# Cross-attention plus mixture of experts on one core: the attention loop's operations in another order on all four engines

## The chip, the cores and the metric

The kernel runs on one core of a Trainium2 chip. The metric is the device time of one execution in microseconds (us). Before the change it is 2391.66 us, the median of 3 runs from 2379.28 to 2403.35 us.

The engines are named as the profile names them: PE (TensorE; its weight loads are listed apart as PEld), DVE (VectorE), ACT (ScalarE), POOL (GpSimd) and SP (SyncE, which here only issues DMAs). Each executes its own instructions in the order in which they were issued and waits for the others at semaphores.

## The reference, cut to what matters

For 32 batches of 256 tokens of width 256, the kernel computes two attention directions with 8 heads of width 64 between the layer-normed x and a context, mixes them with a factor alpha, projects back and adds the result to x; then a mixture of 16 experts of which each token uses 4.

```python
xn = layernorm(x)
q1, k1, v1 = (split_heads(xn @ W) for W in (Wq1, Wk1, Wv1))
q2, k2, v2 = (split_heads(ctx @ W) for W in (Wq2, Wk2, Wv2))
out1 = softmax(q2 @ k1.T * SCALE) @ v1
out2 = softmax(q1 @ k2.T * SCALE) @ v2
x = x + merge_heads(out1 * alpha + out2 * (1 - alpha)) @ Wout + bout
h = layernorm(x)
probs = softmax(h @ gate_w.T)                     # 16 experts
w, idx = top_k(probs, 4); w = w / sum(w)
x = x + sum_k w[k] * (silu(h @ w1[idx[k]]) * (h @ w3[idx[k]])) @ w2[idx[k]]
```

## The kernel before, in words

The kernel has three stages. In the attention stage a loop goes over the 32 batches (`stage_a`). Each of the four computing engines has a function `iteration` that lists its operations for one turn, and the order in it is the order of execution. The expert stage goes over groups of 256 routed rows, and a last stage adds the expert rows up. The change touches the attention stage and the first loads alone.

One turn with batch b as `cur` and batch b-1 as `prev` does the following.

- **Projections.** `project(b, n)` for n = 0 to 11 fills one bank of the matmul memory with half of one of the six projections; matrices are split into a high and a low part, so a product takes three passes. ACT copies the high part out (`proj_evac`, or `value_evac` for the values), and DVE subtracts it from the bank to get the low part (`proj_rest`, not needed for values). n = 0, 1, 2, 3 are queries and keys of the context, 4, 5 its values; 6 to 11 are keys, queries and values of x.
- **Steps.** A batch has 8 steps u, one for each pair of heads and direction. `scores(b, u)` fills two banks; DVE takes row maxima (`row_max`, line 803); ACT takes four exponentials (`exps`, 584); DVE the reciprocals of the sums (`normalise`, 810); POOL multiplies by them in four instructions (`normalise`, 489); PE transposes the probabilities (`probs_t`, 1070); ACT and DVE each copy half out (`probsT_out`, 572 and 709); PE multiplies with the values (`attend`, 1084); after two steps ACT copies the result (`attn_evac`).
- **The rest of a batch.** `out_project` (1102); DVE adds the residual (`x_mid`, 856), takes the statistics of the second layer norm, POOL the power (`rsqrt`, 476), DVE applies them (724, to tile `routed`); PE transposes (995), and `logits` gives the router's scores. The router runs on DVE in five pieces (`read_logits`, `router_top`, `router_onehot`, `router_chosen`, `route`), with `places` on PE between the last two; then POOL sends the batch's rows to their experts in eight indirect DMAs (`send`, 481).
- **Next batch.** SP loads the next context rows and x; PE transposes the context (`context_t`), ACT and DVE split it (646, 814); x is layer-normed, transposed and split (608, 850).

Before the change the steps 0 to 4 and half of 5 are finished in the turn of their own batch; the last `attend`s and `probs_t`s are mixed with projections 0 to 3 of the next turn. Then come the transposed x, `out_project` and projections 4 to 7 in a block, and the transposed second norm. Steps 0 and 1 with projections 8 to 11 follow, and then steps 2 to 7 in a regular order: scores of u, `attend` of u-3, `probs_t` of u-2. On DVE the layer norm of x stands early in the turn as one piece, with its wait for POOL's `rsqrt` inside; on POOL that `rsqrt` stands behind the multiplications of steps 6 and 7 and two of the eight sends of the batch before:

```python
                    for u in range(STEPS):
                        normalise(b, u)
                        if prev and u >= STEPS - 2:
                            ...
                            send(u - (STEPS - 2))
```

All eight banks of the matmul memory are used in the turn: four for scores (`p_s`), two for transposed probabilities (`p_pt`), one for `attend` (`p_av`), one for the rest (`p_x`). Projections borrow them (`proj_bank`), and the waits at the head of `project` and `scores` say when a bank or an operand is free.

## Time and profile before

| what | value |
|---|---|
| median of 3 runs | 2391.66 us |
| the profiled execution's own time | 2381.53 us |
| its span, first to last instruction | 2379.7 us |
| busy share of the span: PE, DVE, ACT, POOL | 83%, 60%, 52%, 51% |
| first projection of batch 1, of batch 31 | 65.86 us, 1584.59 us |
| granted TensorE clock, mean | 0.951 |

A busy share is the time in which the engine has an instruction in work. Matmuls are pipelined: the next starts while the last one's modelled end is still ahead, so PE can show busy time in a short stall. Rows of a timeline give start, duration, engine, line, operation, and in square brackets the idle time of the engine before it with the instruction that ended it.

### The profile page before, as it was taken

Reading aid. Unit: us, or ns where it says so; the run is one execution under the profiler, and the core shown is the slowest. Engines: PE = TensorE matmul, PEld = TensorE weight load, DVE = VectorE, ACT = ScalarE, POOL = GpSimd, SP = SyncE. Lnnn points to the kernel's source line nnn. Section 1 sums busy time; section 2 is a strip of 40 time slices with the busy share of each in tenths; the row PEclk is TensorE's granted clock in tenths of the full one; section 3 lists DMA queues with packets and bytes.
Section 4 is the critical chain, followed back from the end, with each engine's and each line's share of the span. In section 5 each row is a group of like instructions: output and inputs, shape, how many; then the busy total and the mean of one; then the engine's idle time right before and its main releaser. Section 6 shows DMA issues by size and latency. Waiting matters only on the chain.

```text
span 2379.7 us, 53464 instructions
## 1 busy us (share of the span) xinstructions
PE 1984.3 (83%) x15778; PEld 1661.2 (70%) x15779; DVE 1421.8 (60%) x3205; ACT 1245.0 (52%) x3605; POOL 1225.4 (51%) x1683
## 2 busy tenths in 40 slices
PE   6999999999999999999999999996388888888200
PEld 5777777777777777777777777775377787777200
DVE  4665666666666666666666666655454545545576
ACT  5755566655666555666555666554144444444100
POOL 2465556665555655565655556554255555555200
PEclk9999999999999999999999999998699999999755
DMA  4411100011100111000111000113754445554698
GB/s 153 121 39 51 36 31 31 33 40 48 34 31 31 33 51 40 31 31 31 40 49 36 31 31 33 44 38 109 160 150 147 145 146 147 150 146 142 243 346 309
DMA packets 158596, 210.54 MB, mean 88 GB/s; under 512 B 24273, under 2 KB 131425, under 8 KB 158562
## 3 DMA queue, kind: packets, MB, share of 16 engines
q1 hardware_dynamic: 119394, 127.75, 18.7%
q0 software_dynamic: 26112, 71.86, 8.4%
q10 hardware_dynamic: 13056, 10.50, 1.6%
q8 instruction: 18, 0.29, 0.1%
q14 instruction: 16, 0.13, 0.0%
HBM read 113.02 MB, written 97.03 MB: 88 GB/s over the span
## 4 chain that ended last, share of the span: by engine, by line
POOL 34%; issue 34%; PE 16%; DMA 6%; DVE 3%; another core or an unknown queue 3%; ACT 2%; SPq 2%; POOLq 1%; ACTq 0%; DVEq 0%
POOL probs L489 21%; POOL x_rows L481 10%; PE p_gu L1219 8%; PE p_y L1237 3%; DMA z<-mid_rows 3%; DMA out_dram<-z 2%; PE p_xt L1208 2%; POOL x_res L503 2%; PE p_at L1229 1%; POOL rstd L476 1%; DVE xgT_lo L957 1%; ACT xgT_hi L679 1%; SPq L370 1%; DVE z L969 1%
## 5 line engine op out<-in xcount | busy, mean ns | idle before, releaser
L489 POOL TENSOR_TENSOR probs<-probs,inv 128x256 f32<-128x256 f32 x1024 | 597.9, 617 | 518.4 <-DVE inv L810 517.4
L584 ACT ACTIVATE probs<-p_s,nmx 128x256 f32<-128x256 f32 x1024 | 476.9, 493 | 106.6 <-DVE inv L810 55.3
L525 POOL DMA_INDIRECT y_rows<-y_out,xg x288 | 277.1, 962 | 271.8 <-ACT y_out L674 203.3
L803 DVE TENSOR_REDUCE nmx<-p_s 128x4 f32<-128x1024 f32 x256 | 312.4, 1220 | 26.8 <-PE p_s L1054 26.0
L1084 PE MATMUL p_av<-probsT,val 128*64 128x256 f32 x2048 | 277.5, 389 | 27.5 <-DVE probsT L709 20.6
L481 POOL DMA_INDIRECT x_rows<-routed,slot_i x256 | 259.6, 1014 | 79.2 <-issue 68.7
L1070 PE MATMUL p_pt<-ident,probs 128*128 128x128 f32 x2048 | 290.5, 280 | 11.8 <-ACT val L554 9.4
L1070 PEld LDWEIGHTS p_pt<-ident,probs 128*128 128x128 f32 x2048 | 219.5, 141 | 106.2 <-issue 63.1
L1006 PE MATMUL p_s<-rowsT_hi,wp_hi 128*128 128x256 f32 x896 | 268.8, 300 | 12.2 <-DVE rowsT_lo L814 8.5
L1006 PE MATMUL p_s<-rowsT_lo,wp_hi 128*128 128x256 f32 x896 | 253.9, 283 | 0.0
L1006 PE MATMUL p_s<-rowsT_hi,wp_lo 128*128 128x256 f32 x896 | 253.6, 283 | 0.0
L1219 PE MATMUL p_gu<-wgu_hi,xgT_hi 128*128 x576 | 176.3, 306 | 69.4 <-DVE xgT_lo L957 38.5
L584 ACT ACTIVATION_READ_ACCUMULATOR probs<-p_s,nmx 128x1 f32 x1024 | 229.1, 224 | 0.0
L957 DVE TENSOR_TENSOR xgT_lo<-p_xt,xgT_hi 128x512 fp32r<-128x512 f32 x144 | 99.0, 687 | 189.4 <-ACT xgT_hi L679 182.9
L709 DVE COPY probsT<-p_pt 128x512 f32<-128x512 f32 x256 | 174.8, 683 | 56.0 <-PE p_pt L1070 53.0
L1084 PEld LDWEIGHTS p_av<-probsT,val 128*64 128x64 f32 x2048 | 139.0, 136 | 95.3 <-issue 46.0
L1006 PEld LDWEIGHTS p_s<-rowsT_hi,wp_hi 128*128 128x128 f32 x896 | 171.4, 191 | 37.8 <-issue 29.4
L1054 PE MATMUL p_s<-kT_hi,qT_hi 64*128 64x256 f32 x1024 | 170.9, 330 | 20.1 <-DVE qT_lo L826 20.1
L572 ACT COPY probsT<-p_pt 128x512 f32<-128x512 f32 x256 | 155.6, 608 | 49.6 <-PE p_pt L1070 48.6
L1006 PEld LDWEIGHTS p_s<-rowsT_lo,wp_hi 128*128 128x128 f32 x896 | 171.9, 192 | 1.2
L1219 PEld LDWEIGHTS p_gu<-wgu_hi,xgT_hi 128*128 128x128 f32 x576 | 110.0, 191 | 88.6 <-issue 88.0
L1006 PEld LDWEIGHTS p_s<-rowsT_hi,wp_lo 128*128 128x128 f32 x896 | 171.7, 192 | 0.0
(175 smaller groups left out, 4637.7 us busy)
## 6 DMA issues: line engine op xcount, KB each, us to landing
xg<-x_rows SPq DMA_DIRECT2D x144, 257.0 KB
y_in<-y_rows SPq DMA_DIRECT2D x32, 1024.0 KB, 6.3
rows<-in_ctx_dram SPq DMA_DIRECT2D x32, 256.0 KB
x_in<-in_x_dram SPq DMA_DIRECT2D x32, 256.0 KB, 2.7
mid_rows<-x_mid SPq DMA_DIRECT2D x32, 256.0 KB
z<-mid_rows SPq DMA_DIRECT2D x32, 256.0 KB, 7.6
out_dram<-z ACTq DMA_DIRECT2D x32, 256.0 KB, 6.1
y_rows<-y_out,xg POOLq DMA_INDIRECT x288
```

Of the source, the lines that this page charges most:

```text
L481: pool.indirect_dma_start(x_rows, bass.IndirectOffsetOnAxis(ap=slot_i[:, t, k:k + 1], axis=0), routed[:, t, k, :], None).then_inc(rows_sen ...
L489: pool.tensor_tensor(pr[:, h, t, :], pr[:, h, t, :], rc[:, g:g + 1].to_broadcast([P, S]), ALU.mult).then_inc(normed_p, 1)
L525: pool.indirect_dma_start(y_rows, bass.IndirectOffsetOnAxis(ap=xg[r][:, i, D:D + 1].bitcast(I32), axis=0), y_out[r % 4][:, i, :], None).th ...
L572: act.copy(flat(probsT[:, 0, :, :]), p_pt[:, 0, :]).then_inc(pt_out_a, 1)
L584: act.activation(probs[u % 2][:, h, t, :], p_s[:, 2 * (u % 2) + h, t * S:(t + 1) * S], ACT.Exp, bias=nmx[u % 2][:, g:g + 1], accum_out=sum ...
L709: dve.tensor_copy(flat(probsT[:, 1, :, :]), p_pt[:, 1, :]).then_inc(pt_out_b, 1)
L803: dve.tensor_reduce(nmx[i][:, :], p_s[:, 2 * i:2 * i + 2, :].rearrange("p h (t k) -> p (h t) k", t=ST), AX.X, ALU.max, negate=True).then_i ...
L1006: mm = pe.matmul(proj_bank(n)[:, j * S:(j + 1) * S], wp[a][:, w, k, c:c + P], rowsT[w // 3][r][:, k, :], start=(i == 0), stop=(i == 5))
L1054: mm = pe.matmul(p_s[:, 2 * d + h, t * S:(t + 1) * S], qT[d][q][r:r + HEAD_DIM, p, t * P:(t + 1) * P], kT[d][k][r:r + HEAD_DIM, p, :], sta ...
L1070: mm = pe.transpose(p_pt[:, h, k * S + t * P:k * S + (t + 1) * P], probs[u % 2][:, h, t, k * P:(k + 1) * P], ident[:, :])
L1084: mm = pe.matmul(p_av[r:r + HEAD_DIM, 0:S], val[d][:, k, c:c + HEAD_DIM], probsT[:, h, k, :], start=(d == 0 and k == 0), stop=(d == 1 and ...
L1219: mm = pe.matmul(p_gu[:, i, n, :], xgT[i][h][:, n, k, :], wgu[a][:, bass.ds(experts[r], 1), k, :, :].rearrange("p e g i -> p (e g i)"), st ...
```

## The change

All four `iteration` functions list their operations in another order; what is computed in a turn stays the same, save where a batch's work moves to another turn.

- The order of projections is 0, 3, 2, 8, 6, 9, 10, 11, 1, 7, 4, 5. They stand between the steps: 0, 3, 2, 8, 6 between the last steps of the batch before, 9, 10, 11 behind `out_project`, 1, 7 and 4, 5 around the transposed second norm. `scores` of step 1 go ahead of step 0.
- `layer_norm` is split into `norm_stats` and `norm_apply`. For x the statistics are taken a turn earlier, so a turn -1 is added that only prepares batch 0; its loads are asked for earlier, and the weights come in another order.
- `logits` stand near the end of the turn, and the router's other pieces, `places` and all eight sends move into the next turn, so a turn B+1 is added. On POOL the sends stand together between the multiplication of step 7 of batch b-1 and that of step 0 of batch b.
- Projections 6, 7, 8 and the transposed x get other banks; semaphore counts follow the new order.

```diff
+        LOAD_ORDER = (0, 1, 4, 3, 5, 2)
...
-        EARLY_BEFORE = {0: (0, 1, 2), 1: (3,), 2: (4,), 3: (5,)}
...
-        MIDDLE_BEFORE = {0: {5: 0, 6: 1, 10: 2, 11: 3}, 1: {3: 8, 4: 9, 8: 10, 9: 11}}
-        MIDDLE_STEPS = {2: 4, 3: 5, 5: 6, 6: 7}
+        EARLY_BEFORE = {0: (0, 1, 2), 3: (3,), 2: (4,), 8: (5,)}
...
+        MIDDLE_BEFORE = {0: {9: 0, 10: 1, 1: 2, 4: 3}, 1: {3: 8, 8: 9, 9: 10, 1: 11}}
+        MIDDLE_STEPS = {3: 4, 4: 5, 5: 6, 6: 7}
...
+        ORDER = (0, 3, 2, 8, 6, 9, 10, 11, 1, 7, 4, 5)
...
-            if n < 8:
-                return p_s[:, n % 4, :]
-            return (p_s[:, 2, :], p_pt[:, 0, :], p_av[:, :], p_pt[:, 1, :])[n - 8]
+            if n < 6:
+                return p_s[:, (0, 2, 1, 3, 0, 1)[n], :]
+            return (p_x[:, :], p_s[:, 3, :], p_s[:, 2, :], p_pt[:, 0, :], p_av[:, :], p_pt[:, 1, :])[n - 6]
...
-            body(0, True, False, True)
-            body(1, True, True, True)
+            body(-1, True, False, False, False)
+            body(0, True, True, False, False)
+            body(1, True, True, True, False)
             with eng.Fori(2, B - 1) as b:
-                body(b, True, True, True)
-            body(B - 1, True, True, False)
-            body(B, False, True, False)
+                body(b, True, True, True, True)
+            body(B - 1, False, True, True, True)
+            body(B, False, False, True, True)
+            body(B + 1, False, False, False, True)
...
+                if n == 4:
+                    sp.dma_start(x_in[:, :, :], x_dram[0]).then_inc(x_landed, 16)
...
-            sp.dma_start(x_in[:, :, :], x_dram[0]).then_inc(x_landed, 16)
...
-            def iteration(b, cur, prev, following):
+            def iteration(b, nxt, cur, prev, old):
                 if cur:
                     rsqrt(norm1(b))
-                if prev and not (isinstance(b, int) and b == 1):
-                    for i in range(2, ST * TOP_K):
+                if prev:
+                    normalise(b - 1, STEPS - 1)
+                if old:
+                    wait_alone(pool, router_step, ROUTER_STEPS * (b - 1))
+                    wait_alone(pool, copies_set, b - 1)
+                    for i in range(ST * TOP_K):
                         send(i)
+                if cur:
+                    normalise(b, 0)
...
-                    for u in range(STEPS):
+                    for u in range(1, STEPS - 1):
                         normalise(b, u)
-                        if prev and u >= STEPS - 2:
-                            if u == STEPS - 2:
-                                wait_alone(pool, router_step, ROUTER_STEPS * b)
-                                wait_alone(pool, copies_set, b)
-                            send(u - (STEPS - 2))
-                elif prev:
-                    pool.wait_ge(router_step, ROUTER_STEPS * b)
-                    pool.wait_ge(copies_set, b)
-                    for i in range(ST * TOP_K):
...
+                    act.wait_ge(x_t, b + 1)
+                    act.copy(flat(rowsT[1][0][:, :, :]), p_av[:, :]).then_inc(rowsT_hi, 1)
+                    proj_evac(b, 3, flat(kT[1][0][:, 2:4, :]))
...
+                    proj_evac(b, 8, flat(qT[1][0][:, 0:2, :]))
+                    proj_evac(b, 6, flat(kT[0][0][:, 0:2, :]))
...
+                    probsT_out(b, 0)
+                    exps(b, 2)
+                    proj_evac(b, 1, flat(qT[0][0][:, 2:4, :]))
+                    proj_evac(b, 7, flat(kT[0][0][:, 2:4, :]))
...
+                if cur:
+                    value_evac(b, 4, 1)
...
+                if prev:
+                    copies(pb, 0)
+                if cur:
+                    probsT_out(b, 1)
+                    exps(b, 3)
+                    middle_step(b, 3)
+                    attn_evac(b, 0)
+                    probsT_out(b, 2)
+                    exps(b, 4)
...
+                if prev:
+                    copies(pb, 1)
...
+                    probsT_out(b, 3)
+                if nxt:
+                    context_hi(b + 1)
...
+                    exps(b, 5)
...
+                    attn_evac(b, 1)
+                    probsT_out(b, 4)
+                    exps(b, 6)
...
+                if cur:
+                    probsT_out(b, 5)
+                    exps(b, 7)
...
+            def norm_apply(n, src, dst, done):
...
-                wait(dve, rows_sent, 16 * ST * TOP_K * m)
...
+                if old:
+                    router_top(b - 2)
+                    router_onehot(b - 2)
+                    router_chosen(b - 2)
+                if cur:
+                    dve.wait_ge(ctx_t, b + 1)
+                    norm_apply(norm1(b), x_in, lambda t: rows[:, t, :], ln1_set)
+                if prev:
+                    normalise(pb, STEPS - 1)
+                if cur:
                     proj_rest(b, 0, half(qT[0], 0))
...
+                    dve.wait_ge(rowsT_hi, 2 * b + 2)
...
+                if old:
+                    route(b - 2)
+                if cur:
+                    proj_rest(b, 3, half(kT[1], 1))
+                    proj_rest(b, 2, half(kT[1], 0))
+                    proj_rest(b, 8, half(qT[1], 0))
+                    proj_rest(b, 6, half(kT[0], 0))
...
+                    row_max(b, 0)
+                    normalise(b, 0)
+                    row_max(b, 1)
...
+                    norm_stats(norm2(b, cur), x_mid)
+                if cur:
+                    normalise(b, 1)
+                    proj_rest(b, 9, half(qT[1], 1))
+                    row_max(b, 2)
+                    probsT_out(b, 0)
+                if prev:
                     wait(dve, rows_sent, 16 * ST * TOP_K * pb)
-                    layer_norm(norm2(b, cur), x_mid, lambda t: routed[:, t, 0, 0:D], ln2_set)
...
+                    norm_apply(norm2(b, cur), x_mid, lambda t: routed[:, t, 0, 0:D], ln2_set)
+                if cur:
+                    proj_rest(b, 1, half(qT[0], 1))
...
+                if nxt:
+                    dve.wait_ge(x_landed, 16 * (b + 2))
+                    norm_stats(norm1(b + 1), x_in)
+                if cur:
+                    for u in range(3, 6):
+                        row_max(b, u)
+                        normalise(b, u - 1)
+                        probsT_out(b, u - 2)
+                if nxt:
+                    context_lo(b + 1)
+                if cur:
+                    row_max(b, 6)
+                    normalise(b, 5)
+                    probsT_out(b, 4)
                 if prev:
                     read_logits(pb)
...
+                    row_max(b, 7)
+                    normalise(b, 6)
+                    probsT_out(b, 5)
...
+                if n == 0:
+                    pe.wait_ge(rowsT_lo, 2 * b + 1)
                 elif n == 8:
-                    pe.wait_ge(proj_lo, 8 * b + 5)
+                    pe.wait_ge(rowsT_lo, 2 * b + 2)
+                if n == 0:
+                    wait(pe, exp_done, 4 * (STEPS * b - 1))
+                elif n == 3:
+                    wait(pe, exp_done, 4 * STEPS * b)
+                elif n == 6:
+                    if not isinstance(b, int) or b >= 2:
+                        pe.wait_ge(router_step, ROUTER_STEPS * (b - 2) + 15)
                 elif n == 9:
-                    pe.wait_ge(rowsT_lo, 2 * b + 2)
+                    wait(pe, pt_out_a, STEPS * b)
                 elif n == 10:
                     wait(pe, attn_out, PAIRS * b)
-                else:
-                    wait(pe, moeT_lo, b)
+                elif n == 11:
+                    wait(pe, pt_out_b, STEPS * b)
+                elif n == 1:
+                    pe.wait_ge(exp_done, 4 * (STEPS * b + 2))
+                elif n == 4:
+                    pe.wait_ge(exp_done, 4 * (STEPS * b + 3))
...
-                    pe.wait_ge(proj_lo, 8 * b + 5 + 2 * u)
+                if u == 0:
+                    pe.wait_ge(proj_lo, LOWS * b + nth_low(6))
+                elif u == 1:
+                    pe.wait_ge(proj_lo, LOWS * b + nth_low(8))
+                elif u == 3:
+                    pe.wait_ge(proj_lo, LOWS * (b + 1))
+                elif u == 4:
+                    pe.wait_ge(proj_out, PROJS * (b + 1))
                 else:
...
+                if u == 1 and prev:
+                    pe.wait_ge(moeT_lo, b)
...
+                if u == 6 and cur:
+                    pe.wait_ge(rowsT_lo, 2 * b + 4)
+                elif d == 0 and p:
...
+                else:
+                    pe.wait_ge(mid_set, b - 1)
...
+            def rows_t(b):
+                pe.wait_ge(ln1_set, b + 1)
+                wait(pe, attn_out, PAIRS * b - 1)
+                transpose_rows(p_av, lambda t: rows[:, t, :]).then_inc(x_t, 1)
+            def moe_rows_t(m, cur):
+                pe.wait_ge(ln2_set, m + 1)
+                pe.wait_ge(pt_out_b, STEPS * (m + 1) + (1 if cur else 0))
+                transpose_rows(p_pt[:, 1, :], lambda t: routed[:, t, 0, 0:D]).then_inc(moe_t, 1)
...
                 if cur:
...
                     project(b, 0)
                 if prev:
-                    attend(pb, STEPS - 3)
-                    probs_t(pb, STEPS - 2)
...
+                    attend(pb, 5)
+                    probs_t(pb, 6)
+                if cur:
+                    project(b, 3)
+                    rows_t(b)
+                if old:
+                    places(b - 2)
+                if cur:
+                    project(b, 2)
+                if prev:
+                    probs_t(pb, 7)
+                if cur:
+                    project(b, 8)
+                    project(b, 6)
+                if prev:
+                    attend(pb, 6, cur)
+                if cur:
+                    scores(b, 1)
+                    scores(b, 0)
+                if prev:
+                    attend(pb, 7)
+                    out_project(pb, cur)
+                if cur:
+                    project(b, 9)
+                    project(b, 10)
+                    project(b, 11)
+                    scores(b, 2)
+                    probs_t(b, 0)
                     project(b, 1)
...
+                    project(b, 7)
+                if prev:
+                    moe_rows_t(pb, cur)
...
+                    scores(b, 3)
+                    attend(b, 0)
+                    probs_t(b, 1, prev)
+                    scores(b, 4)
+                    attend(b, 1)
+                    probs_t(b, 2)
+                if nxt:
+                    context_t(b + 1)
+                if cur:
+                    scores(b, 5)
+                    attend(b, 2)
+                    probs_t(b, 3)
+                    scores(b, 6)
+                    attend(b, 3)
+                    probs_t(b, 4)
+                if prev:
+                    logits(pb, nxt)
+                if cur:
+                    scores(b, 7)
+                    attend(b, 4)
+                    probs_t(b, 5)
```

## Rows read from the trace of the kernel before

**Rows 1.** Busy time by stretch: stretch, its length, busy of five engines, clock, DMA.
```profile
400.00:800.00 400.00, 381.59 (x3054) 308.38 (x3053) 256.10 (x573) 243.83 (x746) 233.18 (x341) 1.00 0.11 37
```
**Rows 2.** Timeline of PE: project(1, 0) and project(31, 0).
```profile
65.86 0.39 PE L1006 MATMUL p_s<-rowsT_hi,wp_hi 128*128 128x256 f32 x1 [1.37 <-DVE rowsT_lo L814]
...
1584.59 0.39 PE L1006 MATMUL p_s<-rowsT_hi,wp_hi 128*128 128x256 f32 x1 [0.16 <-DVE rowsT_lo L814]
```
**Rows 3.** Waits of PE, 65 to 1635 us: us in total, times, longest.
```profile
PE p_av L1084 <- DVE probsT L709: 18.8, 32, 1.4
```
**Rows 4.** Timeline of PE in one turn: pieces of its work.
```profile
836.47 0.65 PE L995 MATMUL p_pt<-ident,rows 128*128 128x128 f32 x4
836.96 3.62 PE L1102 MATMUL p_x<-wout,attnT 128*128 128x256 f32 x16
840.23 0.58 PE L1016 MATMUL p_s<-wp_hi,rowsT_hi 128*128 128x512 f32 x1
...
849.27 0.18 PE L1111 MATMUL p_x<-wgate,moeT_hi 128*128 128x32 f32 x1
...
850.84 0.39 PE L1054 MATMUL p_s<-kT_hi,qT_hi 64*128 64x256 f32 x2 [0.61 <-DVE qT_lo L826]
851.73 0.39 PE L1006 MATMUL p_pt<-rowsT_hi,wp_hi 128*128 128x256 f32 x1
853.27 0.40 PE L1016 MATMUL p_av<-wp_hi,rowsT_hi 128*128 128x512 f32 x1
...
856.11 0.39 PE L1054 MATMUL p_s<-kT_hi,qT_hi 64*128 64x256 f32 x2
...
858.35 0.39 PE L1054 MATMUL p_s<-kT_hi,qT_hi 64*128 64x256 f32 x2
...
861.33 0.38 PE L1054 MATMUL p_s<-kT_hi,qT_hi 64*128 64x256 f32 x2
```
**Rows 5.** Timelines of POOL, DVE and PE in that turn: the longest stall.
```profile
831.50 1.02 POOL L481 DMA_INDIRECT x_rows<-routed,slot_i  x1 [0.95 <-issue]
832.55 0.73 POOL L476 TENSOR_TENSOR rstd<-ve,mhalf 128x2 f32<-128x2 f32 x1
...
833.31 0.80 DVE L724 TENSOR_SCALAR rows<-x_in,mv,rstd 128x256 f32<-128x256 f32 x2 [3.30 <-POOL rstd L476]
...
835.45 1.08 PE L1084 MATMUL p_av<-probsT,val 128*64 128x256 f32 x8 [1.41 <-DVE probsT L709]
```
**Rows 6.** Timelines of ACT, DVE and POOL in that turn: links of a step.
```profile
826.46 0.60 ACT L559 CAST qT_hi<-p_s 128x512 fp32r<-128x512 f32 x1
...
849.96 0.48 ACT L584 ACTIVATE probs<-p_s,nmx 128x256 f32<-128x256 f32 x1
...
851.76 0.25 ACT L623 ACTIVATE pexp<-lexp 128x32 f32<-128x32 f32 x1
...
850.09 0.69 DVE L826 TENSOR_TENSOR qT_lo<-p_s,qT_hi 128x512 fp32r<-128x512 f32 x1 [0.71 <-ACT qT_hi L559]
...
859.65 1.23 DVE L803 TENSOR_REDUCE nmx<-p_s 128x4 f32<-128x1024 f32 x1
...
861.04 2.33 POOL L489 TENSOR_TENSOR probs<-probs,inv 128x256 f32<-128x256 f32 x4 [2.96 <-DVE inv L810]
```
**Rows 7.** Timeline of POOL: sends inside the loop and behind it.
```profile
839.87 0.96 POOL L481 DMA_INDIRECT x_rows<-routed,slot_i  x1 [0.30 <-issue]
...
1674.55 1.97 POOL L481 DMA_INDIRECT x_rows<-routed,slot_i  x1 [0.30 <-issue]
```
**Rows 8.** Groups by line, 400 to 1200 us: count, busy, mean ns, idle before.
```profile
L724 DVE TENSOR_SCALAR routed<-x_mid,mv,rstd 128x256 f32<-128x256 f32 x32 | 27.3, 892 | 13.5 <-POOL rstd L476 13.5
...
L724 DVE TENSOR_SCALAR rows<-x_in,mv,rstd 128x256 f32<-128x256 f32 x32 | 12.1, 420 | 40.8 <-POOL rstd L476 40.8
```
**Rows 9.** Timeline of SP, then the page's DMA issues (size, us to landing).
```profile
99.61 0.40 SPq L391 DMA_DIRECT2D x_in<-in_x_dram  x1
...
x_in<-in_x_dram SPq DMA_DIRECT2D x32, 256.0 KB, 2.7
```

More of the change, by code:

```diff
@@ L709, in probsT_out, with norm_stats @@
                 dve.tensor_copy(flat(probsT[:, 1, :, :]), p_pt[:, 1, :]).then_inc(pt_out_b, 1)
[L711 removed]
+            def norm_stats(n, src):
                 for t in range(ST):
@@ L873, in iteration @@
                 if cur:
-                    normalise(b, 0)
-                    row_max(b, 1)
-                if prev:
-                    router_top(pb)
-                if cur:
-                    normalise(b, 1)
-                    proj_rest(b, 9, half(qT[1], 1))
-                    for u in range(2, STEPS):
-                        if following and u == 7:
-                            context_lo(b + 1)
-                        row_max(b, u)
-                        if u > 2:
-                            normalise(b, u - 1)
-                        probsT_out(b, u - 2)
-                        if prev and u == 2:
-                            router_onehot(pb)
-                        if prev and u == 3:
-                            router_chosen(pb)
-                        if prev and u == 5:
-                            route(pb)
-                    normalise(b, STEPS - 1)
-                else:
-                    router_onehot(pb)
-                    router_chosen(pb)
-                    route(pb)
+                    row_max(b, 7)
+                    normalise(b, 6)
+                    probsT_out(b, 5)
             stage_a(dve, iteration)
@@ L1072, in probs_t, with attend @@
                     mm.then_inc(pt_done, 1)
-            def attend(b, u):
+            def attend(b, u, cur=True):
                 p, d = u // 2, u % 2
@@ L1158, in iteration @@
                     project(b, 5)
-                    pe.wait_ge(rowsT_lo, 2 * b + 2)
-                    project(b, 6)
-                    project(b, 7)
+                    scores(b, 3)
[4 more added lines that the diff above has]
+                    probs_t(b, 2)
+                if nxt:
+                    context_t(b + 1)
[6 more added lines that the diff above has]
+                    probs_t(b, 4)
                 if prev:
-                    pe.wait_ge(ln2_set, pb + 1)
-                    pe.wait_ge(pt_out_b, STEPS * b)
-                    transpose_rows(p_pt[:, 1, :], lambda t: routed[:, t, 0, 0:D]).then_inc(moe_t, 1)
+                    logits(pb, nxt)
                 if cur:
-                    scores(b, 0)
-                    project(b, 8)
-                if prev:
-                    logits(pb)
-                if cur:
-                    scores(b, 1)
-                    for n in range(9, 12):
-                        project(b, n)
-                    for u in range(2, STEPS):
-                        scores(b, u)
-                        if u >= 3:
-                            attend(b, u - 3)
-                        probs_t(b, u - 2)
-                        if prev and u == 4:
-                            places(pb)
-                        if following and u == 6:
-                            wait(pe, router_step, ROUTER_STEPS * b)
-                            context_t(b + 1)
-                else:
-                    places(pb)
+                    scores(b, 7)
+                    attend(b, 4)
+                    probs_t(b, 5)
             stage_a(pe, iteration)
```

129 lines of the change are left out of this document (45 added, 84 removed).

## The prediction

> **What bounds the kernel now.** I first read busy time by stretch. In the attention loop PE is busy 381.6 of 400 us, the other engines 233 to 256 [rows 1], so what PE does and waits for sets the pace there, and the others matter only when they are late. Then the start of project 0 in turns 1 and 31: 1518.73 us for 30 turns, 50.62 us a turn [rows 2]. Third, what PE's work takes with no wait in it, from starts that follow each other in one turn [rows 4]. One step of the regular part (scores, attend, probs_t) takes 861.33 - 858.35 = 2.98 us; eight are 23.84. A column projection takes 853.27 - 851.73 = 1.54, two row projections 856.11 - 853.27 = 2.84; eight and four of them are 12.32 + 5.68. The output projection takes 3.27, a transposed tile 836.96 - 836.47 = 0.49 (three: 1.47), the logits 850.84 - 849.27 less the 0.61 of wait, 0.96. Sum 47.54; with five tiny matmuls in `places`, taken as 0.2, 47.7. So 2.9 us of each turn are waits. As a matmul's modelled end overlaps a short wait, the busy rows hide part of this.
>
> The waits, last, show what is late. The largest is `attend` of step 7 for DVE's copy of the probabilities: 18.8 us in 32 times, and 1.41 in this turn [rows 3, 5]. That copy is late because it stands behind the layer norm of x on DVE, which idles 3.30 us for POOL's `rsqrt`; POOL ended a send at 832.52 and began the `rsqrt` at 832.55, so it had been queued behind multiplications and a send [rows 5]. The next is scores 1, waiting 0.61 for the low part of project 8 with nothing of weight left between them [rows 4].
>
> **The turn laid out anew.** I take project 0's start as 0, follow the new lists and use durations of these rows: evacuation on ACT 0.60, subtraction on DVE 0.69, row maximum 1.23, four exponentials 1.80 (849.96 to 851.76), four multiplications on POOL 2.33 [rows 6], a send 0.96 + 0.30 = 1.27 [rows 7]; each hand-over is some 0.05, to ACT after a row maximum 0.15. A projection's low half is ready about 1.7 us after its last matmul starts. "Needed" is when PE gets there without a wait.
>
> - *Start.* The statistics of x were taken a turn earlier, so POOL's `rsqrt` stands only behind the multiplication of step 6 (done at 1.9) and ends at 2.65. DVE has used this time for `router_top`, `router_onehot` and `router_chosen` of batch b-2, about 2 us. `norm_apply` 2.7 to 3.5 (0.80, [rows 5]); the transposed x is needed at 5.2, behind project 0, attend 5, probs_t 6 and project 3. The 3.30 and the 1.41 us of now are gone. Step 7's reciprocal comes at 3.5, its multiplication ends at 6.0; probs_t 7 comes at 7.4.
> - *Project 8* (8.4) needs the low half of transposed x: 7.2.
> - *Scores 0* need project 6's low half. Between that projection's last matmul and scores 0 PE now has attend 6 and scores 1, 2.1 us against 1.7: ready 13.0, needed 13.4. The 0.61 wait goes.
> - *Attend 7* (14.4) needs the copied step 7, on DVE behind that low half: 13.6.
> - *POOL's queue.* Route of b-2 ends on DVE at about 8.8; then eight sends in a row take 10.2 us, to 19.1. Queued behind them are the multiplication of step 0 (its sums are ready at 18.1; done 20.3 and 21.4), the second `rsqrt` (22.1), x_res (23.4) and step 1 (25.7). PE needs step 0 at 24.05 and step 1 at 33.5: covered by the output projection, projects 9 to 11 and scores 2. Without that cover the sends would cost 1 to 3 us a turn.
> - *probs_t 0* also needs value 11 out of its bank: 24.0 against 24.05. Here a remnant of 0.1 to 0.3 can stay.
> - *Second norm.* DVE reaches `norm_apply` at 25.95, done 27.0; its transposition is needed at 28.1. The last send, issued at 19.1, has landed by then.
> - *Project 4* (28.6) waits for exponentials of step 2: 27.4. *Scores 3* (31.5) need project 7's low half: 29.7. *Scores 4* (34.5) need value 5: 32.4.
> - *Steps 3 to 7* keep the order that now runs at 2.98 a step. The tightest link is unchanged: the reciprocal of u stands behind the row maximum of u+1, and the multiplication ends 0.2 us before probs_t of u, first half earlier. The context's copy (0.6) and two copies for the router are ACT's extras; per step ACT has about 2.4 of 2.98 us, and the logits, now in this stretch, give it 0.96 more.
> - *SP.* The context load follows transposed x at 5.8, wanted 31 us later. The load of x follows x_res at 23.4, lands 2.7 later [rows 9], and is wanted at 30.2. In turn 1 alone SP is late with padding rows: the load of x went out at 99.61 [rows 9], 33.8 us into that turn, landing at 36.5 against 31 wanted: +5 us once.
>
> No link is later than PE. So the turn tends to 47.7; I leave 0.4 of small waits, 48.1, a gain of 2.5 a turn, and 31 turns (1 to 31) give 78 us.
>
> **Start and end**, which no row of before shows in the new order. Start: from -15 (project(1, 0) comes at 65.86, 15.2 above a turn, all that could go) to +4 (x's landing 2.7, `rsqrt` 0.73 and `norm_apply` 0.80 now ahead of the first low weights [rows 5, 9]). I take 0, as the weights' landing ends that wait in either order. End: the last router was alone behind its batch already; two sends more, 2.5 us, move behind step 7, and the statistics no longer wait for the sends: -3 to +3, taken as 0. Mean of 31 turns against sum: 78 - 5 = 73, and 2381.53 - 73 = 2308.5. The median of the runs lies 10.1 above the profiled execution; I stay at 2309 and keep the 10 for the range.
>
> **A rule of the pages.** DVE's application of the second norm takes 892 ns where POOL's x_res runs beside it, that of x 420 where POOL mostly rests [rows 8]. In the new order POOL ends step 1 at 25.7 and DVE starts at 25.95.
>
> The Trainium skill (SBUF — State Buffer, "Who interferes with whom") says that VectorE and GpSimd share a port pair that one instruction holds exclusively, so the second to start waits for all of the first. The 892 against 420 ns agree. By it a POOL 0.3 us later would hold both instructions for one multiplication of 0.6 each, 28.2 instead of 27.0, and the sum would be some 3 us higher, 2312; by the rows alone it stays at 2309.
>
> **Rivals.**
> - *Thin margins don't hold.* Scores 0 have 0.4 us, attend 7 0.8, probs_t 0 none, the steps 0.2. If DVE and POOL lag by about 0.5 in this new crowd (route and four low halves follow each other on DVE from 7.1 to 13.0), waits of 0.5 at scores 0, 0.5 at probs_t 0 and some 0.2 in the steps remain: 49.3 a turn, a gain of 40 less 5, 2346. For it: even now the regular part shows waits in the steps with the context. Against it: each margin is counted with hand-overs. Chance 0.13.
> - *The waits only move.* If the new block from project 3 to attend 7 gives PE the 2.9 us back as waits for DVE, nothing is gained: 2381.5 + 5, about 2387. It needs a DVE late by 3 us at scores 0; DVE is busy 256 of 400 us [rows 1]. Chance 0.07.
> - *Slower: sends hold POOL.* Inside the loop a send takes 1.27 us with its gap, behind it, beside heavy DMA traffic, 1.97 + 0.30 [rows 7]. If a block of eight took 2.27 each, POOL would be free at 27.1, step 0's second half ready at 29.4 and PE 4.9 us late at probs_t 0; the turn 47.7 + 4.9 = 52.6, or 62 us more in 31 turns, 2449 with the 5. It decides from about 1.65 us a send: 13.2 us instead of 10.2 use up the cover, and slower than now it gets from 2.0. For it: the block has nothing between its sends. Against it: six of the eight already go in a row now, at 1.27. Chance 0.06.
>
> **How the numbers follow.** The forecast, 2309, has 0.74. Its own range: no remnant and 15 us off the start give 2381.5 - 90 - 15 + 5 = 2282; a remnant of 1.2 us (gain 53), +7 at start and end, +5 and the 10 between profiled and median run give 2351. The range 2282 to 2352 holds nearly all of this case and half of the first rival, about 0.79. A measurement can tell about 1% (24 us) from no change: faster by over 1%, below 2368, takes the forecast and the first rival, with a little off for what could add up against them, 0.84; within 1% the second rival and that little, 0.09; slower 0.07.
>
> **What would show it.** Right: in the changed kernel project 0 recurs every 48 us; PE's wait for the copied step 7 and for low halves at scores is below 0.2 a turn; DVE's wait for the `rsqrt` of x is near nothing; sends go at 1.27 in a row with POOL's next multiplication over before probs_t 0. Wrong: PE idling at probs_t 0 for POOL (the slower rival), at scores 0 or attend 7 for DVE (the other two), or a first turn much longer than 65.86.

## The result, and the profile after

The changed kernel is slower: 2462.50 us, the median of 10 runs (2454.00 to 2477.70), against 2393.74 us for the kernel before, measured beside it (10 runs, 2376.49 to 2412.78). The ratio is 1.031, 95% interval 1.027 to 1.035. The forecast was 2309 us, with a range of 2282 to 2352. The profiled spans are 2462.4 and 2379.7 us, 82.7 us apart. Of these, 2.2 come ahead of project(1, 0) (68.06 against 65.86), 69.6 in the 30 turns from there, and 10.9 behind project(31, 0). A turn takes (1656.38 - 68.06) / 30 = 52.94 us where it took 50.62 [rows 2].

The timeline of PE, project(1, 0) and project(31, 0):

```profile
68.06 0.36 PE L1047 MATMUL p_s<-rowsT_hi,wp_hi 128*128 128x256 f32 x1
...
1656.38 0.36 PE L1047 MATMUL p_s<-rowsT_hi,wp_hi 128*128 128x256 f32 x1
```

Busy time by stretch, columns as in [rows 1]:

```profile
400.00:800.00 400.00, 362.85 (x2849) 297.64 (x2849) 232.52 (x540) 233.29 (x705) 214.31 (x319) 0.94 0.10 34
```

PE is busy 362.85 us where it was busy 381.59 [rows 1]. Its waits from 65 to 1730 us (total, times, longest):

```profile
PE p_x L1180 <- ACT attnT L595: 125.6, 26, 4.9
...
PE p_av L1145 <- DVE probsT L741: 5.4, 3, 3.5
...
PE p_pt L1129 <- POOL probs L512: 1.6, 2, 1.1
```

The wait for the copied step 7 went from 18.8 to 5.4 us [rows 3], as forecast. One new wait outweighs everything that was gained: `out_project` (L1180) for ACT's last `attn_evac` (attnT, L595), up to 4.9 us in 26 turns, 125.6 us in all.

The timelines of PE, ACT, DVE and POOL in one turn, cut to the rows that matter:

```profile
820.51 1.08 PE L1145 MATMUL p_av<-probsT,val 128*64 128x256 f32 x8
821.53 0.39 PE L1111 MATMUL p_s<-kT_hi,qT_hi 64*128 64x256 f32 x2
...
823.15 1.08 PE L1145 MATMUL p_av<-probsT,val 128*64 128x256 f32 x8
824.16 1.56 PE L1180 MATMUL p_x<-wout,attnT 128*128 128x256 f32 x6
830.58 4.63 PE L1180 MATMUL p_x<-wout,attnT 128*128 128x256 f32 x10 [4.86 <-ACT attnT L595]
834.66 0.78 PE L1047 MATMUL p_pt<-rowsT_hi,wp_hi 128*128 128x256 f32 x1
...
821.70 0.59 ACT L591 COPY probsT<-p_pt 128x512 f32<-128x512 f32 x1 [0.49 <-PE p_av L1145]
830.16 0.37 ACT L595 COPY attnT<-p_av 128x256 f32<-128x256 f32 x1 [7.87 <-remote]
...
821.85 0.68 DVE L741 COPY probsT<-p_pt 128x512 f32<-128x512 f32 x1
827.40 1.23 DVE L837 TENSOR_REDUCE nmx<-p_s 128x4 f32<-128x1024 f32 x1 [4.87 <-remote]
...
818.72 1.06 POOL L504 DMA_INDIRECT x_rows<-routed,slot_i  x1 [2.75 <-DVE target L829]
820.09 0.96 POOL L504 DMA_INDIRECT x_rows<-routed,slot_i  x1 [0.31 <-issue]
...
827.68 0.96 POOL L504 DMA_INDIRECT x_rows<-routed,slot_i  x1 [0.31 <-issue]
832.67 1.75 POOL L512 TENSOR_TENSOR probs<-probs,inv 128x256 f32<-128x256 f32 x3 [4.02 <-DVE inv L844]
```

PE's last product of attend 7 is recorded at 823.15 to 824.2, yet the ACT copy that needs nothing else starts at 830.16. DVE's row maximum of step 0 starts at 827.40, though scores 1 and 0 are recorded from 821.53 to 823.2. Both idles are marked "remote": no record ends just ahead of them. The eight sends run from 818.72 to 828.64. They take 1.27 us each, as in [rows 7], and POOL is free 4.02 us before step 0's sums come: POOL is not late.

The trace also has the times at which semaphores change (a few are missing). A semaphore's change is the signal for which the other engines wait. Set against the recorded end of the product that raises it, in this turn:

```
product      recorded end   its signal   late by
attend 6        821.60        821.62       0.02
scores 1        822.50        823.01       0.51
scores 0        823.22        827.27       4.05
attend 7        824.23        830.13       5.90
```

Everywhere else in the turn TensorE's signals come 0.01 to 0.03 us behind the recorded end, those of ACT, DVE and POOL 0.01. So the stall is TensorE's own signals, late beside the sends; that the sends are the cause is for the experiments to show.

After the wait the granted clock is at the lower level. Stretches of that turn, columns as above:

```profile
825.00:829.60 4.60, 0.72 (x4) 0.29 (x2) 1.23 (x1) 0.00 (x0) 2.89 (x3) 0.99 0.32 116
829.60:836.20 6.60, 5.62 (x16) 4.72 (x17) 2.15 (x4) 4.14 (x17) 2.32 (x4) 0.50 0.00 0
836.40:842.00 5.60, 5.60 (x42) 4.67 (x41) 2.84 (x8) 2.49 (x4) 4.28 (x6) 1.00 0.29 94
```

Having had next to nothing to multiply for 4.86 us, PE runs from 829.60 to 836.20 at 0.50, which is 1.2 GHz. The ten products left of `out_project` take 834.66 - 830.58 = 4.08 us, 0.41 each, where those ahead of the wait follow each other in 0.22.

### The profile page after: what moved, and what is told of

Its sections match the earlier page's. It is cut to its first block, busy times and chain, and to the rows that moved or that the text cites. A ratio compares the mean times of both kernels' runs of the same rounds, so it can differ in the third digit from the quotient of the medians.

```text
span 2462.4 us, 53309 instructions
## 1 busy us (share of the span) xinstructions
PE 2010.1 (82%) x15778; PEld 1692.8 (69%) x15779; DVE 1392.2 (57%) x3205; ACT 1253.8 (51%) x3605; POOL 1214.0 (49%) x1683
## 4 chain that ended last, share of the span: by engine, by line
PE 71%; another core or an unknown queue 12%; DMA 6%; DVE 4%; issue 3%; ACT 2%; SPq 2%; POOL 1%; DVEq 0%; ACTq 0%; POOLq 0%
PE p_s L1047 11%; PE p_pt L1129 10%; PE p_av L1145 9%; PE p_s L1111 7%; PE p_gu L1300 7%; PE p_x L1180 5%; PE p_y L1318 4%; PE p_s L1057 3%; DMA z<-mid_rows 2%; PE p_pt L1047 2%; DMA out_dram<-z 2%; PE p_xt L1289 2%; PE p_x L1047 2%; PE p_pt L1057 2%
## 5 line engine op out<-in xcount | busy, mean ns | idle before, releaser
L504 POOL DMA_INDIRECT x_rows<-routed,slot_i x256 | 252.8, 987 | 170.2 <-DVE target L829 95.9
L1129 PE MATMUL p_pt<-ident,probs 128*128 128x128 f32 x2048 | 279.9, 280 | 10.0 <-issue 4.9
L1180 PE MATMUL p_x<-wout,attnT 128*128 128x256 f32 x512 | 180.2, 515 | 131.2 <-ACT attnT L595 125.6
L1180 PEld LDWEIGHTS p_x<-wout,attnT 128*128 128x128 f32 x512 | 127.0, 259 | 178.5 <-ACT attnT L595 136.1
L1047 PE MATMUL p_s<-rowsT_hi,wp_hi 128*128 128x256 f32 x768 | 231.5, 301 | 8.2 <-DVE wp_lo L857 8.2
L1047 PE MATMUL p_s<-rowsT_hi,wp_lo 128*128 128x256 f32 x768 | 218.1, 284 | 0.0
L1047 PE MATMUL p_s<-rowsT_lo,wp_hi 128*128 128x256 f32 x768 | 218.1, 284 | 0.0
L1145 PEld LDWEIGHTS p_av<-probsT,val 128*64 128x64 f32 x2048 | 130.7, 137 | 75.7 <-issue 6.5
L1300 PE MATMUL p_gu<-wgu_hi,xgT_lo 128*128 x576 | 164.3, 285 | 0.3 <-issue 0.3
L1300 PE MATMUL p_gu<-wgu_lo,xgT_hi 128*128 x576 | 163.5, 284 | 0.0
```

The costliest lines, as they stand in the source:

```text
L504: pool.indirect_dma_start(x_rows, bass.IndirectOffsetOnAxis(ap=slot_i[:, t, k:k + 1], axis=0), routed[:, t, k, :], None).then_inc(rows_sen ...
L1047: mm = pe.matmul(proj_bank(n)[:, j * S:(j + 1) * S], wp[a][:, w, k, c:c + P], rowsT[w // 3][r][:, k, :], start=(i == 0), stop=(i == 5))
L1129: mm = pe.transpose(p_pt[:, h, k * S + t * P:k * S + (t + 1) * P], probs[u % 2][:, h, t, k * P:(k + 1) * P], ident[:, :])
L1145: mm = pe.matmul(p_av[r:r + HEAD_DIM, 0:S], val[d][:, k, c:c + HEAD_DIM], probsT[:, h, k, :], start=(d == 0 and k == 0), stop=(d == 1 and ...
L1180: mm = pe.matmul(p_x[:, t * D:(t + 1) * D], attnT[:, c, t * P:(t + 1) * P], wout[:, c, :], start=(c == 0), stop=(c == PAIRS - 1))
L1300: mm = pe.matmul(p_gu[:, i, n, :], xgT[i][h][:, n, k, :], wgu[a][:, bass.ds(experts[r], 1), k, :, :].rearrange("p e g i -> p (e g i)"), st ...
```

## The experiments

Two theories. Theory A: GpSimd's block of indirect sends delays TensorE's signals. Theory B: the new order of PE does it by itself (two scores in a row, attend 7, an `out_project` that waits), and the sends only stand beside it. The table gives medians over turns: how late the signals come, and a turn's length as the mean distance of `out_project`'s starts from turn 5 to 30. Each row is read from one profiled execution; where a ratio is given below, several were timed. In e1, e2, e5, e6 and e8 rows are left out or sent to fixed places, so only the loop of these is read. e1 and e2 ran on one chip and e9 on another, with turns of 46.21, 46.22 and 46.22. A version e4, with all sends held until attend 7 is signalled, has no result; e10 comes nearest to it.

| kernel | scores 1 | scores 0 | attend 7 | others that are late | turn, us |
|---|---|---|---|---|---|
| before | 0.02 | 0.02 | 0.01 | out_project, up to 1.5 | 50.51 |
| changed | 0.48 | 4.04 | 5.88 | | 53.34 |
| e1 no sends | 0.02 | 0.02 | 0.02 | | 46.21 |
| e2 sends by SyncE | 0.02 | 0.02 | 0.02 | | 46.22 |
| e3 cover | 0.58 | 4.15 | 6.02 | projects 9 and 11: 4.5, 3.2 | 51.20 |
| e5 four sends | 0.57 | 1.36 | 0.43 | | 46.57 |
| e6 before, by SyncE | 0.02 | 0.02 | 0.02 | | 49.19 |
| e7 split 3, 3, 2 | 0.56 | 0.02 | 0.02 | | 46.79 |
| e8 short sends | 4.82 | 6.97 | 6.05 | | 53.69 |
| e9 split, earlier pair | 0.56 | 0.02 | 0.02 | project 1: 0.4 | 46.22 |
| e10 split 0, 6, 2 | 0.02 | 0.02 | 0.02 | projects 10 and 11: 3.0, 1.7; scores 2: 0.9 | 49.28 |
| e11 paced | 0.02 | 0.13 | 0.02 | | 61.55 |

**e1: no sends.** The edit in POOL's iteration (and DVE's and SyncE's waits for `rows_sent` gone with it):

```
-                    for i in range(ST * TOP_K):
-                        send(i)
```

> The changed kernel without its 256 indirect sends of the routed rows; the expert stage reads padding rows only, and 32 MB are filled before it, so that the whole time is not comparable and the attention loop alone is read. Theory A (the eight sends in a row delay TensorE's completions): the signals of scores 0 and of attend 7, which came 4.05 us and 5.9 us after the recorded end of their last product, come within 0.1 us; out_project no longer waits 4.86 us for attnT; the turn falls from 53.3 us to 48 to 48.5 us. Rival B (the new order of TensorE itself does it: two scores in a row, attend 7, then an out_project that waits): lags and wait stay, the turn stays above 52 us.

All lags are gone and the turn falls to 46.21 us, below the 48 that A had named. B falls: the order by itself stalls nowhere. Busy time by stretch:

```profile
400.00:800.00 400.00, 400.00 (x3320) 333.13 (x3320) 269.49 (x639) 266.37 (x803) 180.61 (x298) 1.00 0.06 18
```

PE is busy 400.00 of 400 us at the full clock.

**e2: the same rows sent by SyncE.**

```
+                    for i in range(ST * TOP_K):
+                        t, k = i // TOP_K, i % TOP_K
+                        sp.dma_start(x_rows[i * P:(i + 1) * P, :], routed[:, t, k, :]).then_inc(rows_sent, 16)
```

> The changed kernel with the same eight blocks of 128 rows per turn sent at the same place by SyncE as plain transfers to fixed rows; the expert stage reads padding rows, and 32 MB are filled before it, so the loop alone is read. If it is the moving of the rows (1.07 MB per turn out of routed) that delays TensorE, the lags of scores 0 and attend 7 stay above 2 us and the turn stays above 51 us. If it is GpSimd's own part of an indirect send, the lags go under 0.1 us and the turn is 48 to 48.5 us, as without sends.

The timeline of SyncE shows eight transfers in one turn at the place of the sends:

```profile
821.67 3.80 SPq L413 DMA_DIRECT2D x_rows<-routed  x8
```

No signal is late, and the turn is 46.22 us. So it is not the moving of 1.07 MB out of `routed` but GpSimd's indirect way of sending it. (The issuing engine, the indirection and the scattered destinations change together here; the run does not part them.) The Trainium skill (DMA: Bandwidth & Descriptors, "SWDGE vs HWDGE vs iDMA") says that descriptors of a transfer that GpSimd issues are made in software on its cores, and that transfers issued by SyncE do not take that path and so escape the interference that it has with VectorE; of TensorE it says nothing there. In this case they escape the delay of TensorE's signals as well: 46.22 us a turn against 53.34.

**e3: projects 9 and 11 ahead of `out_project`.**

```
                     attend(pb, 7)
-                    out_project(pb, cur)
                 if cur:
                     project(b, 9)
-                    project(b, 10)
                     project(b, 11)
+                if prev:
+                    out_project(pb, cur)
+                if cur:
+                    project(b, 10)
```

> The changed kernel with projects 9 and 11 (1.43 us and 1.36 us) between attend 7 and out_project. If TensorE's products are done in time and only their signals come late, the wait of out_project falls from 4.86 us by 2.8 us to about 2 us, the turn from 53.3 us to about 50.5 us, the whole from 2462 us to about 2380 us. If TensorE itself is behind in that stretch, the two projects come late as well, their signals lag by 3 us or more, and the turn stays at 53 us (2450 to 2470 us).

PE's waits from 400 to 1200 us, then its timeline in one turn:

```profile
PE p_pt L1129 <- ACT val L573: 34.6, 15, 2.3
PE p_x L1180 <- ACT attnT L595: 30.3, 14, 2.2
```

```profile
237.72 0.39 PE L1047 MATMUL p_pt<-rowsT_hi,wp_hi 128*128 128x256 f32 x1
...
240.64 1.46 PE L1180 MATMUL p_x<-wout,attnT 128*128 128x256 f32 x6
244.25 1.99 PE L1180 MATMUL p_x<-wout,attnT 128*128 128x256 f32 x8 [2.15 <-ACT attnT L595]
```

The wait falls to 2.15 us, as the first reading there said. But a sign of the second came too: the signals of projects 9 and 11 are over 3 us late. A second wait of 2.3, for value 11, follows from that and takes part of the gain back; the turn, 51.20, lies between the two readings. The ratio to the kernel before is 1.003 (1.002 to 1.004): 2438.82 against 2431.01 us, on a chip where the kernel before is slower than above. What settles whether TensorE or only its signals are late is one turn's sequence: attend 7 is signalled at 243.80, project 9 at 243.92, project 11 at 244.00. Two projections of 1.4 us each can't be multiplied in 0.2 us; they were done in time, and three signals came out together. The last send of that turn had started at 241.25.

The Trainium skill (Perfetto Trace Analysis, "Tensor Engine Instruction (MATMUL, LD_WEIGHTS)") says that the end shown for a product is computed, and that the signal follows when PSUM has acknowledged the bytes. That is why no row of PE shows the delay, and only the semaphores do.

**e5: four sends of the eight.**

```
-                    for i in range(ST * TOP_K):
+                    for i in range(ST * TOP_K // 2):
```

> The changed kernel with four of the eight indirect sends of a turn, at the same place (the others are left out; the expert stage reads padding rows and 32 MB are filled before it, so the loop alone is read: 46.2 us a turn without sends, 53.3 us with eight). If the delay of TensorE's signals grows only after the third send in a row, scores 1 is signalled within 0.6 us and scores 0 and attend 7 no more than 2 us late, and the turn is 46 to 48 us; if every send delays alike, half of the delay is left: attend 7 about 3 us late, the turn near 50 us.

Scores 0 are 1.36 us late, attend 7 is 0.43, and the turn is 46.57: within 0.4 us of no sends at all. Half the sends leave far less than half of the delay.

**e6: the kernel before with its rows sent by SyncE** (an edit like e2's, at the end of SyncE's iteration).

> The kernel before with its eight blocks of rows per turn sent by SyncE as plain transfers to fixed rows (expert stage as in the runs before: padding rows; the loop alone is read, 50.5 us a turn). If the indirect sends cost the old order little, because out_project alone is signalled late (0.63 us), the turn stays within 1 us of 50.5 us, so that the new order's gain without sends (46.2 us a turn) is the order's own. If they set the old order's waits too, the turn falls by 2 us or more.

The turn falls by 1.3 us, to 49.19: more than the one reading allowed and less than the other. TensorE's signal of `out_project`, late by 0.63 us in the turn of the rows and by up to 1.5 in others, and POOL's time for its sends may each be part of it; the run does not separate them. With e2 it gives the order's own gain, both with the rows sent by SyncE: 49.19 - 46.22 = 2.97 us a turn.

**e7: the sends split 3, 3, 2.** The transposition for the router also moves behind project 5 and into bank p_x, so that it can wait for the last sends; the lists of ACT and DVE follow.

```
-                    for i in range(ST * TOP_K):
+                    for i in range(3 if cur else ST * TOP_K):
                         send(i)
+                    if cur:
+                        wait_alone(pool, av_done, STEPS * b)
+                        for i in range(3, 6):
+                            send(i)
 ...
+                    normalise(b, 1)
+                    if old:
+                        for i in range(6, ST * TOP_K):
+                            send(i)
```

> The changed kernel with the eight sends split: three as soon as the router is done, three after attend 7 has been signalled, two after step 1's multiplication; the transposition for the router goes after project 5 into bank p_x, so that it can wait for the last sends. If three sends in a row leave TensorE's signals nearly in time, scores 0 and attend 7 are signalled within 0.3 us, out_project no longer waits for attnT, and the turn is 46.2 to 47.5 us: about 2265 to 2310 us where the kernel before takes 2393 us (ratio 0.945 to 0.965). If each send costs wherever it stands, the turn stays above 50 us (ratio 0.99 or more).

Only scores 1 are still late, by 0.56 us, and nothing waits for them. The ratio is 0.950 (0.947 to 0.953), 2309.20 against 2429.78 us. What is left are DVE's write of the normalised rows, which waits for the last sends, and PE behind it (400 to 1200 us):

```profile
DVE routed L766 <- DMA x_rows<-routed,slot_i: 16.7, 17, 1.5
...
PE p_x L1047 <- DVE routed L766: 6.4, 17, 0.9
```

**e8: eight sends of 16 rows each.**

```
-        ... ap=slot_i[:, t, k:k + 1], axis=0), routed[:, t, k, :], None)
+        ... ap=slot_i[0:16, t, k:k + 1], axis=0), routed[0:16, t, k, :], None)
```

> The changed kernel with its eight indirect sends in one block, each of 16 rows in place of 128 (the other rows are left out; the expert stage reads padding rows and 32 MB are filled before it, so the loop alone is read). If what holds TensorE's signals is the number of rows that GpSimd hands to the queue, scores 0 and attend 7 are signalled within 0.5 us and the turn is 46.2 to 46.8 us; if it is the number of sends in a row, whatever they carry, attend 7 is still 4 us or more late for as long as the block runs and the turn stays above 50 us.

The second reading holds: with an eighth of the rows, attend 7 is 6.05 us late and the turn 53.69. A send of 16 rows takes POOL almost as long as one of 128 (0.85 against 0.96):

```profile
829.24 0.85 POOL L507 DMA_INDIRECT x_rows<-routed,slot_i  x1 [0.30 <-issue]
```

**e9: the last pair ahead of step 1's multiplication.** e7's `normalise(b, 1)` goes behind its last loop.

> The split 3, 3, 2 with the last two sends ahead of step 1's multiplication in place of behind it. The write of the normalised rows, which waited 1.0 us a turn for the last rows to land, no longer waits, and TensorE's 0.4 us at the router's transposition go: turn 46.8 to 46.2 to 46.5 us, 10 to 17 us of the whole, ratio to the kernel before 0.943 to 0.948. Rival: step 1's multiplication becomes late in its place and the ratio stays at 0.950 or rises.

The best version: ratio 0.944 (0.942 to 0.946), 2289.60 against 2425.83 us, 136 us less. No wait of PE is left from 400 to 1200 us, and the turn is that without sends, 46.22. POOL's sends in one turn, and PE's busy time:

```profile
822.32 1.06 POOL L504 DMA_INDIRECT x_rows<-routed,slot_i  x1 [2.75 <-DVE target L836]
...
828.62 0.96 POOL L504 DMA_INDIRECT x_rows<-routed,slot_i  x1 [2.71 <-PE p_av L1154]
...
836.57 1.06 POOL L504 DMA_INDIRECT x_rows<-routed,slot_i  x1 [0.18 <-issue]
```

```profile
400.00:800.00 400.00, 400.00 (x3319) 333.71 (x3319) 269.73 (x628) 264.89 (x796) 249.85 (x367) 1.00 0.12 42
```

**e10: split 0, 6, 2.** e9 with `range(0 if cur else ...)` and `range(0, 6)`.

> As the run beside it, but no send before attend 7 and six in a row after it, beside out_project, projects 9 to 11 and scores 2. If more than three sends in a row hold TensorE's signals whatever it multiplies, the signals of projects 9 and 10 come 1 us or more late, the values 10 and 11 and probs_t 0 with them, and the turn is 47.5 to 49.5 us; if only scores and attend suffer, the signals are in time and the turn stays below 47.3 us.

Now scores 1 and 0 and attend 7 are in time and projects 10 and 11, which end behind the fourth send's start, are late instead; project 9, which the expectation named too, is in time. In one turn the sends start from 477.26 to 483.69. The signals of `out_project` (480.12) and project 9 (481.55) are in time; those of project 10, project 11 and scores 2 come together at 485.87, 485.95 and 486.08. It is the block that counts, not what PE multiplies. The changed kernel has a turn that shows the same: its first send starts at 872.82, the second only at 877.18, and there scores 0 and attend 7 are in time (0.02) and projects 9, 10 and 11 are 3.77, 2.46 and 1.18 us late. PE's waits from 400 to 1200 us:

```profile
PE p_pt L1138 <- ACT val L581: 31.7, 15, 2.2
```

The run also answers whether ACT's signals are held. Its timelines of ACT and DVE in that turn:

```profile
482.25 0.60 ACT L586 CAST qT_hi<-p_pt 128x512 fp32r<-128x512 f32 x1
...
482.88 0.69 DVE L867 TENSOR_TENSOR qT_lo<-p_pt,qT_hi 128x512 fp32r<-128x512 f32 x1 [0.30 <-issue]
```

DVE's subtraction needs ACT's copy, which ends at 482.85, and it starts 0.03 us later (so in all turns), while TensorE's signal of project 10, due at 482.92, is out only at 485.87. ACT's signal is in time beside the same sends.

**e11: each send waits until its rows have landed.**

```
                         send(i)
+                        wait_alone(pool, rows_sent, 16 * (ST * TOP_K * (b - 2) + i + 1))
```

> The changed kernel with its eight sends at the same place, GpSimd waiting after each until its rows have landed (some 2.4 us a send in place of 1.27, so that the block ends near 28 us of the turn, step 0's multiplication follows it and probs_t 0 waits 5 us or more: the turn stays above 50 us for that reason, and only the lag of the signals is read). If it is sends issued while earlier ones are still under way that hold TensorE's signals, scores 0 and attend 7 are signalled within 0.3 us; if it is the count of sends since the last pause of several us, whatever is under way, attend 7 is 3 us or more late again.

No signal is more than 0.25 us late, with the same eight sends from the same place on. At this pace scores 0 and attend 7 stand beside the second send alone; what tells more is that `out_project`, projects 9 to 11 and scores 2, beside the third to the fifth, are in time too (0.01 to 0.02 us). So it is not the number of sends, but that they follow closely, with earlier ones still under way. Whether the distance of 1.27 us or the rows still under way matter, the run does not part. A paced send costs 3.2 to 3.7 us, more than the 2.4 expected, and the turn is 61.55 us:

```profile
807.14 0.96 POOL L504 DMA_INDIRECT x_rows<-routed,slot_i  x1 [2.24 <-DMA x_rows<-routed,slot_i]
810.34 0.96 POOL L504 DMA_INDIRECT x_rows<-routed,slot_i  x1 [2.24 <-DMA x_rows<-routed,slot_i]
```

## Why the prediction was wrong

**The step that failed** is "POOL's queue": "eight sends in a row take 10.2 us ... Queued behind them are the multiplication of step 0 ..., the second `rsqrt` ..., x_res ... and step 1", "covered by the output projection, projects 9 to 11 and scores 2". It counted the sends' cost in POOL's queue alone. The 1.27 us a send was right. POOL was not late either, though the 4.02 us for which it waits for step 0's sums are themselves due to the stall; an estimate without it, from rows of that turn, is 828.64 + 2.33 = 830.97 for step 0's multiplication, against some 833 at which PE would have come (824.23 for attend 7 and the 8.7 us from there to scores 2 in e1). But the sends also hold TensorE's signals, a cost that the prediction put at nothing. It had laid them beside scores 0 and attend 7, with margins of 0.4 and 0.8 us. The stall costs 53.34 - 46.22 = 7.1 us a turn. The wait of 4.86, the ten products at the lower clock level, 10 x (0.41 - 0.22) = 1.9, and the start of project 9 at that level make up about that.

**Where before showed it.** The warning stood in the kernel before:

```profile
841.33 0.69 DVE L856 TENSOR_TENSOR x_mid<-p_x,x_res 128x512 f32<-128x512 f32 x1 [2.86 <-PE p_x L1102]
```

`x_mid` began 0.75 us after `out_project`'s recorded end (836.96 + 3.62, [rows 4]), beside a block of six sends, and the signal there was 0.63 us late, in other turns 1.4 to 1.5. The prediction does not mention that idle.

**The work and the links.** The order's own gain, forecast as 2.5 us a turn, is 2.97 (49.19 to 46.22, both with the rows sent by SyncE), and the waits forecast to go did go. DVE's application of the second norm takes 439 ns on the mean where it took 892 [rows 8], and 407 in e2 without the stall, so the conflict with x_res, priced at some 3 us, did not come. The turn, forecast at 48.1, is 46.2 without sends: PE's work was summed as 47.7, and the remnant of 0.4 did not come either. The pieces of [rows 4] were taken between starts where the shape changes; steady pieces are shorter: by their signals in e1 a column projection takes 1.43 against 1.54 and a step 2.95 against 2.98, while `out_project` takes 3.64 against 3.27.

**Start and end.** Project(1, 0) comes 2.2 us later, inside -15 to +4. Behind project(31, 0) there are 10.9 us more, but not at the attention stage's end. The first product of the expert stage, in the kernel before and in the changed one:

```profile
1706.84 0.57 PE L1219 MATMUL p_gu<-wgu_hi,xgT_hi 128*128 x1
...
1778.43 0.57 PE L1300 MATMUL p_gu<-wgu_hi,xgT_hi 128*128 x1
```

From project(31, 0) to there it is 122.25 us before and 122.05 after, inside -3 to +3. The 11 us lie behind, 672.9 against 684.0 us, in stages that the change does not touch. They are not shown to be the change's: executions of the kernel before differ by up to 36 us, and these stages take 706 to 710 us in e3, e7, e9 and e10, on other chips, which may also be why the kernel before is slower there.

**The rivals.** The slower one named the right place, the block of eight sends, and came to 2449 us. But its mechanism, POOL late at probs_t 0, did not happen (1.6 us of such waits in all); that its time is near is chance. The other two did not occur. That a block on one engine could reach PE without standing in its way was no rival at all, and 0.07 for slower was too little for a block never run at that place.

## What to carry to other kernels

Indirect sends from GpSimd cost more than their own queue: beside more than three in a row a busy TensorE's signals came up to 7 us late, whether it multiplied scores, values or projections, and with sends of 16 rows as with 128. Put them in groups of at most three with a pause or other work of that engine between (2.7 us in e9), and beside work whose results nobody wants at once. Here that, with the router's transposition moved behind project 5, gave a ratio to the kernel before of 0.944 where the changed kernel has 1.031. When an engine idles for something that the rows show as done, set the semaphore's own time against the recorded end before looking for another cause.

## What the runs showed of the hardware that was not expected

- TensorE's signals come 0.01 to 0.03 us behind the recorded end, but up to 6.97 us behind it while GpSimd issues indirect sends 1.15 us apart (e8; 5.88 with 1.27 us in the changed kernel). Those behind the first three sends are in time or at most 0.6 us late; with 3.2 us between sends, none is over 0.25 us late (e11). TensorE goes on multiplying meanwhile (e3).
- The Trainium skill (SBUF — State Buffer, "Who interferes with whom") says that only the port pair of VectorE and GpSimd causes contention, and that TensorE and ScalarE never wait on anyone. The products agree with it (e3); the signals of TensorE, which it does not speak of, do wait: 5.88 us behind attend 7.
- Only TensorE's signals were seen held. ACT's copy in e10 is followed by DVE within 0.03 us in the midst of the block, and in the changed kernel DVE's row maximum of step 0 ends at 828.62 and is signalled 0.01 us later, while attend 7's signal is out at 830.13.
- Open is by which path. In the last turn of the changed kernel, where PE has only the end of the old batch and idles between, attend 6, attend 7 and `out_project` are signalled within 0.02 us beside the same eight sends. So the sends alone are not enough. SyncE's transfers are not the other condition: in turn 31 it issues none between 1634.77 and 1680.71, and attend 7 is 4.41 us late there. That a densely fed PE is, was not tried.
